# A reordered head: normalisation before the butterflies, a later load of w2, other PSUM banks for the Hadamard products, a later split of the projection weights

**Profiler page.** The page is one execution under the profiler, slowest core; times in us unless marked ns, Lnnn a source line. Parts: engine busy times, 40 slices in busy tenths (PEclk is TensorE's granted clock), DMA queues, the critical chain, the costliest instruction groups (busy, mean ns, idle before and its releaser), DMA issues.

```text
span 648.4 us, 11636 instructions
## 1 busy us (share of the span) xinstructions
PE 598.6 (92%) x3862; PEld 408.3 (63%) x3862; DVE 425.2 (66%) x814; ACT 299.8 (46%) x452; POOL 144.3 (22%) x214
## 2 busy tenths in 40 slices
PE   1798999997959888999999999999998999999996
PEld 0587888886858643343434343444345989889885
DVE  6786535457388857788888888888854454645432
ACT  1542333332248635657666666666665232332321
POOL 4223000014071232232424242424241010100000
PEclk9998999997989869999999999999999999999999
DMA  9300000000016850121202021220000000000000
GB/s 305 121 2 1 1 1 0 0 0 0 0 26 177 248 137 2 51 58 43 75 25 74 25 74 42 57 67 9 2 2 1 1 2 32 2 32 0 23 10 33
DMA packets 25936, 28.49 MB, mean 44 GB/s; under 512 B 4144, under 2 KB 22576, under 8 KB 25904
## 3 DMA queue, kind: packets, MB, share of 16 engines
q1 hardware_dynamic: 25904, 28.08, 15.1%
HBM read 19.48 MB, written 8.39 MB: 43 GB/s over the span
## 4 chain that ended last, share of the span: by engine, by line
PE 86%; DVE 6%; issue 3%; ACT 2%; DMA 1%; SPq 1%; POOL 0%; DVEq 0%; ACTq 0%; POOLq 0%
PE bank L480 27%; PE pair L495 13%; PE bank L660 11%; PE pair L645 10%; PE bank L618 10%; PE bank L573 3%; PE pair L439 3%; PE bank L624 2%; DVE xn L953 2%; PE pair L467 1%; PE bank L583 1%; DVE mp L1134 1%; PE bank L633 1%; DMA w_raw<-in_w2t 1%; PE pair L601 1%
## 5 line engine op out<-in xcount | busy, mean ns | idle before, releaser
L1134 DVE TENSOR_REDUCE mp<-bank 128x1 f32<-128x512 f32 (+3 forms) x304 | 181.1, 655 | 42.8 <-PE bank L624 28.6
L480 PE MATMUL bank<-xt,w 128*128 (+1 forms) x768 | 190.8, 398 | 2.5 <-DVE xt L961 2.5
L879 ACT ACTIVATE probs<-pair 128x1024 f32<-128x1024 f32 (+1 forms) x192 | 150.1, 812 | 72.8 <-PE pair L645 71.7
L480 PEld LDWEIGHTS bank<-xt,w 128*128 128x128 f32 x768 | 142.5, 192 | 31.1 <-DVE xt L961 2.9
L495 PE MATMUL pair<-w,uh 128*128 128x256 f32 x512 | 103.8, 286 | 3.1 <-DVE ul L1022 1.7
L618 PE MATMUL bank<-ks,qs 96*128 96x512 bf16 (+3 forms) x384 | 101.7, 336 | 2.6 <-DVE mp L1134 1.6
L1017 DVE TENSOR_TENSOR u<-u,bank 128x512 f32<-128x512 f32 x64 | 43.8, 684 | 85.7 <-PE bank L480 84.9
L645 PE MATMUL pair<-qs,ks 99*128 99x512 bf16 (+3 forms) x384 | 93.9, 329 | 0.7 <-ACT probs L879 0.4
L788 ACT CAST uh<-u 128x512 fp32r<-128x512 f32 x64 | 39.6, 620 | 111.1 <-DVE u L1017 108.9
L495 PEld LDWEIGHTS pair<-w,uh 128*128 128x128 f32 x512 | 85.0, 193 | 6.6 <-DVE w L1027 2.2
L660 PE MATMUL bank<-probs,vg 128*32 128x512 f32 (+3 forms) x768 | 82.3, 500 | 0.9 <-ACT probs L879 0.7
(11 more groups left out here) (107 smaller groups left out, 509.2 us busy)
## 6 DMA issues: line engine op xcount, KB each, us to landing
parts<-stage SPq DMA_DIRECT2D x32, 192.0 KB, 2.9
qs<-parts SPq DMA_DIRECT2D x16, 192.0 KB, 2.9
qs<-parts SPq DMA_DIRECT2D x48, 64.0 KB, 2.6
ks<-parts SPq DMA_DIRECT2D x16, 192.0 KB, 3.0
ks<-parts SPq DMA_DIRECT2D x48, 64.0 KB, 2.6
x<-in_x SPq DMA_DIRECT2D x4, 512.0 KB, 9.5
out_tokens<-x SPq DMA_DIRECT2D x4, 512.0 KB, 3.0
w_raw<-in_w2t SPq DMA_DIRECT2D x1, 1024.0 KB, 6.3
```

The source lines that it names most:

```text
L480: last = nc.tensor.matmul(ps[hc % 2][:], w[:, wp, d, hc * P:(hc + 1) * P], xt[:, bass.ds(c, 1), xp, d, :].rearrange("p o t -> p (o t)"), s ...
L879: nc.scalar.activation(probs[:, s % RING, 2 * p:2 * p + 2, 0:CH - q0], ps_s[p][:, :, 0:CH - q0], ACT.Exp, scale=SCALE).then_inc(p_done, 1)
L1134: nc.vector.reduce_max(mp[:, at:at + heads], src[:, 0:heads * n].rearrange("p (h n) -> p h n", n=n), AX.X).then_inc(ring_free, 1)
```

**Old kernel.**

| what | us |
|---|---|
| device time, median of 3 runs (lowest, highest) | 649.28 (649.05, 651.19) |
| the profiled execution: time, span | 650.13, 648.4 |
| PE, DVE, ACT, POOL busy in the span | 598.6, 425.2, 299.8, 144.3 |
| PE busy in the first 4.4 us; in 4.4 to 18.9 us | 0.00; 1.94 |
| PE busy in 60 to 180 us | 114.83 |
| `x` chunk 0 landed; first differences (POOL) end | 4.41; 11.07 |
| first W1 half, first W3 half: start of the work on them (ACT) | 9.40; 10.80 |
| normalisation of chunk 0, of chunk 1, of chunk 3 | 5.56, 1.38, 2.69 |
| split of Wqkv and Wo on POOL: four instructions | 1.88, 3.51, 0.96, 1.27 |
| twelve `down` matmuls at 57.41 us, at 62.68 us, in the chain | 2.52, 1.43 |

**Computes.**

```python
def ffn(x):                              # W1, W3: (1024, 256), W2: (256, 1024)
    hidden = silu(x @ W1.T) * (x @ W3.T)
    return fwht(hidden) @ W2.T           # Walsh-Hadamard transform over 1024, scaled by 1/sqrt(1024)

x = x + 0.5 * ffn(layernorm(x))
x = x + attention(layernorm(x))          # 16 heads of 16, masked softmax, Wqkv, bqkv, Wo, bo
x = x + 0.5 * ffn(layernorm(x))
```

**Modification.** The load of `w2_raw` moves behind `ident` and the first halves of W1 and W3. On VectorE the normalisation of chunk 0 and the first two weight splits come before the first butterfly; on GpSimd the butterflies wait for that normalisation. The Hadamard products go to `ps_t` instead of `ps_down`, and `down(hc)` waits for the part of W2 that it reads, not for all of it; the wait for all of it moves ahead of the next transposes. GpSimd begins to split Wqkv and Wo when all four chunks are normalised.

```diff
--- before.py
+++ after.py
@@ -330,13 +330,13 @@
         def _(sp):
             x_t = x_d.rearrange("(t p) n -> p t n", p=P)
             sp.dma_start(x[:, 0:TPC, :], x_t[:, 0:TPC, :]).then_inc(ld_x[0], 16)
-            sp.dma_start(w2_raw[:], w2t_d.rearrange("(c p) n -> p c n", p=P)).then_inc(ld_w2, 16)
             sp.dma_start(ident[:], ident_d).then_inc(ld_ident, 16)
             for i in range(2):
                 cols = slice(i * HIDDEN // 2, (i + 1) * HIDDEN // 2)
                 for raw, w_d, loaded in ((w1_raw, w1t_d, ld_w1), (w3_raw, w3t_d, ld_w3)):
                     sp.dma_start(raw[:, :, cols], w_d.rearrange("(c p) n -> p c n", p=P)[:, :, cols]).then_inc(loaded[i], 16)
                 if i == 0:
+                    sp.dma_start(w2_raw[:], w2t_d.rearrange("(c p) n -> p c n", p=P)).then_inc(ld_w2, 16)
                     sp.dma_start(had[:], had_d).then_inc(ld_had, 16)
                     sp.dma_start(chunk_of(x, 1), chunk_of(x_t, 1)).then_inc(ld_x[1], 16)
             for c in range(2, NC):
@@ -528,16 +528,15 @@
                     pe.wait_ge(fly_diff, 3)
                 if i >= 2:
                     pe.wait_ge(w2_lo, i - 1)
-                nc.tensor.matmul(ps_down[:, i % 2, :], had[:], fly_out(i),
+                nc.tensor.matmul(ps_t[:, i % 2, :], had[:], fly_out(i),
                                  start=True, stop=True).then_inc(had_ps, 1)
 
             def first_extra(hc):
                 if hc < 2:
                     hadamard(2 * hc)
                     hadamard(2 * hc + 1)
-                if hc == 1:
+                if hc == 2:
                     pe.wait_ge(w2_lo, NH // 2)
-                    pe.wait_ge(w2_hi, NH // 2)
                 if hc in (2, 4, 6):
                     norm_transposes("IN", hc // 2)
 
@@ -551,6 +550,7 @@
                 up(hc, 0, hc)
                 first_extra(hc)
                 if hc >= 1:
+                    pe.wait_ge(w2_lo, (hc + 1) // 2)
                     down(hc - 1, hc - 1, 0)
 
             with pe.Fori(1, NC) as c:
@@ -807,7 +807,7 @@
 
             def w2_part(i):
                 act.wait_ge(had_ps, i + 1)
-                nc.scalar.activation(w2[:, 0, 2 * i:2 * i + 2, :], ps_down[:, i % 2, :].rearrange("p (a n) -> p a n", a=2),
+                nc.scalar.activation(w2[:, 0, 2 * i:2 * i + 2, :], ps_t[:, i % 2, :].rearrange("p (a n) -> p a n", a=2),
                                      ACT.Copy, scale=W2_SCALE).then_inc(w2_hi, 1)
 
             w13_part(0)
@@ -1025,17 +1025,17 @@
             def w2_part(i):
                 dve.wait_ge(w2_hi, i + 1)
                 nc.vector.scalar_tensor_tensor(
-                    w2[:, 1, 2 * i:2 * i + 2, :], ps_down[:, i % 2, :].rearrange("p (a n) -> p a n", a=2), W2_SCALE,
+                    w2[:, 1, 2 * i:2 * i + 2, :], ps_t[:, i % 2, :].rearrange("p (a n) -> p a n", a=2), W2_SCALE,
                     w2[:, 0, 2 * i:2 * i + 2, :].bitcast(F32), ALU.mult, ALU.subtract).then_inc(w2_lo, 1)
 
             dve.wait_ge(ld_x[0], 16)
             statistics("IN", 0)
-            butterflies(0)
             normalise("IN", 0)
             w13_part(0)
             w13_part(1)
+            butterflies(0)
+            fill_lo("IN", 0)
             butterflies(1)
-            fill_lo("IN", 0)
             butterflies(2)
             for hc in range(NH):
                 if hc in (0, 2, 4):
@@ -1229,6 +1229,7 @@
 
             pool.wait_ge(pool_const, 1)
             inverse_deviation("IN", 0)
+            pool.wait_ge(xn_done, 1)
             for stage_no in range(3):
                 if stage_no:
                     pool.wait_ge(fly_sum, stage_no)
@@ -1239,6 +1240,7 @@
                 nc.gpsimd.tensor_tensor(d_, a, b, ALU.subtract).then_inc(fly_diff, 1)
             for c in range(1, NC):
                 inverse_deviation("IN", c)
+            pool.wait_ge(xn_done, NC)
             for n, (w, raw, loaded) in enumerate(((wqkv, wqkv_raw, ld_wqkv), (wo, wo_raw, ld_wo))):
                 pool.wait_ge(loaded, 16)
                 nc.gpsimd.tensor_copy(w[:, 0], raw[:]).then_inc(wsplit_hi, 1)
```

**Forecast.** TensorE was taken as nearly always busy after the first up product at 18.92 us, so head gains should reach the end. 649.3 less 3.9 (head) less 3.0 (split) gave 642.4 us, range 639.5 to 646.0.

**After the run.** The kernel needs nearly the same time, 0.29% less.

| kernel | median us (lowest, highest, runs) |
|---|---|
| before | 650.08 (647.81, 651.75, 20) |
| after | 648.34 (645.93, 650.85, 20) |

The ratio is 0.9971, with a 95% interval of 0.996 to 0.9983: the change makes the kernel faster by 0.29%, about 1.9 us of 650, and not by the 6.9 us of the forecast. The profiled execution of after took 647.67 us with a span of 645.8, that of before 650.13 with 648.4.

What follows compares the result with a forecast made beforehand.

Steps and rivals of the forecast that it cites:

- The fast normalisation of the first chunk: VectorE in the head: runs alone from about 7.8 to 9.2 us; first up product near 13.6, 5.3 us earlier.
- The start of the butterflies: Head: w2 lands near 10.7 us, three stages of 3.34 us end near 20.8; Hadamard products start 2.5 us earlier.
- The clock behind the wait: TensorE's wait before the Hadamard products lowers the clock; part of the slower case near 651.5 us, slower given chance 0.03.
- The wait of the first down product: TensorE in the head: the 1.41 us wait for the last part of w2 goes.
- Sum of the head: Start of the kernel: earlier Hadamard products (2.5 us) and the vanished down product wait (1.41 us) give about 3.9 us.
- The split: GpSimd's split of Wqkv near 55 us: moving it saves some 3.6 us, less 0.6 for a low part, giving 3.0.
- the collision that goes: Near 55 us: the 3.51 us split of Wqkv holds up a low part and the last normalisation; removal saves some 3.6 us.

**Why the prediction was wrong.**

The main cause of the measured outcome: only the later split of the projection weights gains time, and the reordered head gains nothing. In the head, TensorE computes the Hadamard products in two pairs, behind the up products of hidden blocks 0 and 1. The first pair starts 0.92 us earlier than before, the low clock behind TensorE's wait for the butterflies takes 1.75 us back, and the shorter way from the second pair to the up product of hidden block 5 gives 0.82. In the trace of after that up product starts at 46.91 us, before it started at 46.90; behind the split the first addition to x, that of the first chunk's result, starts 3.34 us earlier. With the later split put alone into the kernel before it took 0.9964 of its time (0.9949 to 0.9978); with the head alone 1.0035 (1.0017 to 1.0053).

- **The fast normalisation of the first chunk: right.** With GpSimd idle beside it, it takes 1.38 us instead of 5.56, and the first up product starts at 14.33 us instead of 18.92. The forecast said 13.6; VectorE's part of filling the transposed x stands behind the first butterfly, which waited for w2.
- **The start of the butterflies: the term that was mis-sized first.** The forecast let w2 land at 10.7 us; it landed at 11.85, and at 11.59 to 13.33 in four other traces with the new order of loads. The stages then took 3.5 us each, where the forecast had 3.34 and some issue. The Hadamard products so started at 22.38 us, not 20.8: 0.9 us gained, not 2.5.
- **The clock behind the wait: the step that failed.** The forecast saw that TensorE would wait for the butterflies, and named a lower clock behind it only as a way in which the change could come out slower; the sum has no term for it. In after TensorE waits 2.76 us, and the granted clock is 0.67 and then 0.50, of which 0.50 is the lower level, 1.2 GHz. The four Hadamard matmuls take 3.48 us instead of 1.88. With 11 matmuls whose result nobody reads put into the wait, the four take 1.96, and the way from the first pair of Hadamard products to the second falls from 6.23 us to 4.53 (4.48 in before): 1.7 us. The page "TensorE: Matmul & The Clock Gate" of the Trainium skill says in "What's actually happening" that the throttled clock is the default and activity releases it; the trace agrees, with 1.96 us against 3.48.
- **The wait of the first down product: it goes, but it was priced too high.** The forecast counted all of its 1.41 us as gain. That product no longer waits for all of w2 and starts 1.15 us earlier. But from the second pair of Hadamard products to the up product of block 5 it takes 18.30 us instead of 19.12, so at block 5 0.82 us of it are left: the low parts of w2, of the hidden block and the next normalisation on VectorE hang on that second pair too. The second pair is 0.83 us late, and so the lead is gone. The six traces with the new head show 18.30 to 18.31 us there, the two with the old one 19.12 and 19.13.
- **Sum of the head: 3.9 us forecast, 0 found** (0.92 - 1.75 + 0.82, where the forecast had 2.5 and 1.41). What comes close to the forecast is the head with w2 loaded early, 3.07 us earlier at block 5 than before: there the Hadamard products start at 20.98 us, the clock stays at 1.00, block 5 starts at 43.83, and the kernel takes 0.9916 of the time before, 3.7 us under the change in the same comparison. With GpSimd's differences cut to a quarter (part of the work left out) block 5 starts at 42.70 and the time is 0.9899. So the late end of the butterflies is what held the head back, through the wait and the clock behind it; the later load of w2 is the part of the change that made it late.
- **The split: right, 3.0 forecast and 3.34 found** in the trace. The forecast took 3.6 us for the collision that goes, and the up product of block 7 starts 3.60 us earlier. The split now meets a low part instead of a normalisation; that low part takes 3.47 us instead of 0.69 and delays the down product that reads it, which costs 0.26 us and not the 0.6 set aside for it. "SBUF — State Buffer" of the Trainium skill, section "Who interferes with whom", says that a VectorE instruction with two inputs in SBUF contends with a GpSimd instruction that reads SBUF, and that one with at most one SBUF input, outside the two-port modes, does not. The trace agrees: the low part (two SBUF inputs) started 0.58 us behind GpSimd's 3.50 us instruction and ended 0.55 us after it, while a product with one input in PSUM, in the kernel before, took 0.69 us inside GpSimd's instruction. That a single tensor is read from SBUF was no protection for the first normalisation, which took 5.56 us beside GpSimd's differences.

What stays open: of the 3.34 us at the first addition the two traces keep 2.6 at the end, and the medians 1.7. In the traces 0.2 us are lost by 173 us and 0.6 in the projections and the suffix sums behind; no run shows why. The start of block 5 also differs between two traces of the same old head, 46.90 us in before and 47.59 with the later split put into it, as the first up product took 4.54 us in the one and 5.31 in the other; so the 0 of the head holds to some 0.7 us. Whether the head beside the later split costs something or nothing is also open, as the intervals of the whole change and of the split alone overlap.

**What to carry to other kernels.**

A gain at the start of a chain is worth only what the slowest of the joining chains allows: here x was ready 4.6 us earlier, but w2 was moved back to pay for it, and both meet at TensorE 8 us later. When a reorder makes TensorE wait in a new place, price the products behind the wait at the lower clock too; with a wait of 2.76 us that cost 1.7 us more. A long GpSimd instruction that reads SBUF is best put where the VectorE work beside it reads PSUM or has slack: here one line added for that gave all that this change gave.

**What the runs showed of the hardware.**

The order of the loads changed their rate, which I had not expected. The traffic view from 0 to 24 us has one figure in GB/s for each slice of 0.6 us; first the change, then the change without its later split, then the change with w2 loaded early.

```profile
GB/s 0 0 0 113 352 373 180 116 181 311 399 396 386 326 311 348 382 381 359 351 362 365 382 387 382 369 352 353 358 353 382 393 385 361 327 293 270 151 5 0
```

```profile
GB/s 0 0 0 111 329 381 184 112 154 188 246 249 280 323 372 386 386 383 358 347 353 356 369 379 379 377 365 367 350 360 353 382 375 376 359 349 328 216 170 132
```

```profile
GB/s 0 0 0 85 348 382 328 379 375 335 325 368 341 232 379 410 365 385 377 362 386 389 389 364 365 350 350 346 369 391 399 391 350 301 293 269 17 0 0 0
```

With W1 and W3 behind the first chunk of x the rate falls to 112 to 188 GB/s for about 2 us from 3.6 us on, and in the second of the three it stays under 290 up to 7.8 us; with w2 in that place it stays above 230. So the same bytes (x, ident, the first halves of W1 and W3, and w2) were in at 11.85 and 13.33 us, against 10.79 with w2 early and 10.80 before. All five traces of the new order show the drop, and none of the three of the old one does; what in the new order slows the transfers stays open.

The granted clock is printed as 1.00 before 20 us in all traces, but the first up product takes 4.54 to 5.43 us, nearly all from the third on 2.91. In after the first six matmuls of that first product took 2.97 us (14.33 to 17.30, where the first result is read). The view does not show the low speed of the first products; their durations do.

The longer waits of TensorE from 20 us on and the granted clock behind them, as means over 2 or 3 us: after 2.76 us it was 0.67 and 0.50 (the change), after 2.63 us 0.62 and 0.53 and after 2.32 us 0.60 (the head alone), after 1.86 us 0.71 (before); after 1.41 us (before), 0.85 (the change with matmuls in the wait) and 0.73 (w2 early) it stayed at 1.00.
